# Indirect gathers of a graph kernel's edge loop, issued without a bounds check

### Which function is being tuned?

```python
xs = x[:, :C] @ (W_in2f_s / np.sqrt(C))
xv = jnp.einsum('nci,cf->nfi', x[:, C:].reshape(n, C, 3), W_in2f_v) / np.sqrt(C)
sj = xs[idx_j]
vj = xv[idx_j]
u = r_ij / jnp.linalg.norm(r_ij, axis=-1, keepdims=True)
...
h = shifted_softplus(f_ij @ Wf1 + bf1)
W = (h @ Wf2 + bf2) * rcut_ij[:, None]
...
agg = jax.ops.segment_sum(x_ij, idx_i, num_segments=n)
...
x = x + _L0_gnn_ref(_layernorm(x, axis=-1), src, dst, edge_attr_20, edge_weight, edge_attr_3, ...)
x = x + _L0_ffn_ref(_layernorm(x, axis=-1)[None], ...)[0]
```

### What does the change do?

The two gathers of the edge loop lose the arguments `bounds_check` and `oob_is_err`. The register that held the bound, and the instruction that filled it, go with them. Which rows are gathered, into which buffers, in which order and after which waits is the same.

```diff
                     nc.gpsimd.indirect_dma_start(
                         out=recs[:, q % RING, k, :], out_offset=None, in_=rec_d,
-                        in_offset=bass.IndirectOffsetOnAxis(ap=inv_i[:, t:t + 1], axis=0),
-                        bounds_check=PADDED, oob_is_err=False).then_inc(recs_in[q % RING], 16)
+                        in_offset=bass.IndirectOffsetOnAxis(ap=inv_i[:, t:t + 1], axis=0)).then_inc(recs_in[q % RING], 16)
...
                     nc.gpsimd.indirect_dma_start(
                         out=gath[:, t % GRING, :], out_offset=None, in_=table_d,
                         in_offset=bass.IndirectOffsetOnAxis(
-                            ap=recs[:, q % RING, k, R_DST:R_DST + 1].bitcast(I32), axis=0),
-                        bounds_check=NODES - 1, oob_is_err=False).then_inc(rows_in[t % GRING], 16)
+                            ap=recs[:, q % RING, k, R_DST:R_DST + 1].bitcast(I32), axis=0)).then_inc(rows_in[t % GRING], 16)
```

### What did one profiled run look like?

How to read it: one execution, slowest core, us unless ns; L and a number is a source line. 1 busy time by engine, 2 the same in 40 slices (tenths; PEclk the granted TensorE clock), 3 DMA queues, 4 the chain that set the end, 5 groups by cost and what they waited for, 6 DMA issues and landing times. The chain is left out here.

```text
span 2084.2 us, 29145 instructions
## 1 busy us (share of the span) xinstructions
PE 1558.0 (75%) x7353; PEld 891.9 (43%) x7353; DVE 1167.0 (56%) x3170; ACT 862.0 (41%) x2326; POOL 764.7 (37%) x752
## 2 busy tenths in 40 slices
PE   0377857877877787776776777777778837999997
PEld 0243324443444444443443444444445715555554
DVE  9989936655656556556656656656657652111110
ACT  0278834544544544444544544544444401111111
POOL 0001064554554554554554554554552001121121
PEclk9999978899889888899989888989899957999999
DMA  4210022232332232232232222222223212453421
GB/s 174 112 34 8 1 71 71 80 81 73 80 85 79 73 83 78 80 85 79 75 90 79 70 75 69 70 75 69 70 75 57 97 83 75 117 168 113 146 73 21
DMA packets 62324, 166.59 MB, mean 80 GB/s; under 512 B 14739, under 2 KB 21283, under 8 KB 61637
## 3 DMA queue, kind: packets, MB, share of 16 engines
q0 software_dynamic: 43904, 106.09, 19.9%
q1 hardware_dynamic: 18364, 59.89, 7.9%
HBM read 147.83 MB, written 18.08 MB: 80 GB/s over the span
## 5 line engine op out<-in xcount | busy, mean ns | idle before, releaser
L892 PE MATMUL PS<-prod,oneh 128*64 128x256 f32 x2064 | 554.1, 424 | 95.0 <-DVE region_s L764 61.4
L412 POOL DMA_INDIRECT recs<-rec_d,inv_i x344 | 343.8, 999 | 622.9 <-DVE prod L753 445.6
L506 ACT ACTIVATE oneh<-oneh,recs 128x64 f32<-128x64 f32 x1032 | 283.7, 338 | 599.9 <-DVE oneh L740 437.6
L764 DVE TENSOR_TENSOR region_s<-region_s,PS 128x512 f32 x344 | 236.2, 687 | 527.1 <-remote 368.4
L892 PEld LDWEIGHTS PS<-prod,oneh 128*64 128x64 f32 x2064 | 300.8, 154 | 289.4 <-issue 152.5
L885 PE MATMUL PS<-prod,oneh 128*64 128x256 f32 x1376 | 420.2, 450 | 0.0
L424 POOL DMA_INDIRECT gath<-table_d,recs x344 | 344.3, 1001 | 115.3 <-issue 103.6
L873 PE MATMUL PS<-wf_sb,h_t 128*128 128x512 f32 x688 | 339.4, 624 | 2.9 <-DVE h_t L731 2.9
L864 PE MATMUL PS<-rec_t,wf_sb 128*128 128x128 f32 x688 | 136.7, 360 | 226.8 <-ACT rec_t L486 226.8
L864 PEld LDWEIGHTS PS<-rec_t,wf_sb 128*128 128x128 f32 x688 | 116.5, 255 | 294.8 <-ACT rec_t L486 293.2
L513 ACT COPY PS<-c_rep 128x512 f32<-128x512 f32 x340 | 198.6, 584 | 79.7 <-DVE prod L753 79.2
(11 more groups left out here) (239 smaller groups left out, 1490.2 us busy)
## 6 DMA issues: line engine op xcount, KB each, us to landing
region_r<-wu SPq DMA_DIRECT2D x16, 512.0 KB
region_r<-wd SPq DMA_DIRECT2D x16, 512.0 KB
region_u<-wu SPq DMA_DIRECT2D x16, 512.0 KB, 5.6
region_u<-wd SPq DMA_DIRECT2D x16, 512.0 KB, 6.5
recs<-rec_d,inv_i POOLq DMA_INDIRECT x344
gath<-table_d,recs POOLq DMA_INDIRECT x344
region_u<-rec_in SPq DMA_DIRECT2D x1, 5168.0 KB, 15.6
rec_d<-region_u SPq DMA_DIRECT2D x1, 5168.0 KB
```

Of the source, the lines that this page charges most:

```text
L412: nc.gpsimd.indirect_dma_start(out=recs[:, q % RING, k, :], out_offset=None, in_=rec_d, in_offset=bass.IndirectOffsetOnAxis(ap=inv_i[:, t: ...
L506: last = nc.scalar.activation(oneh[:, slot, 1 + i, :], oneh[:, slot, 0, :], ACT.Copy, scale=recs[:, r, k, R_VEC + i:R_VEC + i + 1])
L764: nc.vector.tensor_tensor(block, block, PS[:, bank, :], ALU.add).then_inc(flushed, 1)
L892: return nc.tensor.matmul(to, oneh[:, slot, 1 + i, :], prod[:, slot, P_Q:P_B + i + 1:1 + i, :], start=i == 0, stop=i == 2, skip_group_chec ...
```

### How long did it take before?

| | |
|---|---|
| median of 3 runs | 2090.99 us (2089.16 to 2096.17) |
| profiled execution, its own time | 2086.57 us |
| profiled execution, span | 2084.2 us |
| PE, DVE, ACT, POOL busy | 75%, 56%, 41%, 37% of the span |
| gathers of records (L412) | 344, busy 343.8 us, 999 ns each |
| gathers of table rows (L424) | 344, busy 344.3 us, 1001 ns each |
| idle time of POOL before L412 | 622.9 us, of which 445.6 us until a product of DVE (L753) |
| idle time of DVE before a flush (L764) | 527.1 us, of which 368.4 us with the releaser "remote" |

### What was expected?

The prediction took POOL's burst of gathers, with VectorE's turn behind it, to bound the edge loop. 2091 us less 10 for the MOVEs and 10 for the check gave 2071 us, between 2030 and 2098.

### Did it help?

Change in run time: +0.69%.

| | before | after |
|---|---|---|
| median | 2092.12 us (2082.84 to 2102.19) | 2109.86 us (2090.85 to 2134.85) |
| ratio, after to before | | 1.0069, 95% interval 1.0050 to 1.0088 |
| profiled execution, its own time / span | 2086.57 / 2084.2 us | 2096.49 / 2094.4 us |
| a gather of records / of rows | 999 / 1001 ns | 947 / 949 ns |
| POOL busy | 37% of the span | 728.4 us, 35% |

The changed kernel is 0.7% slower by the ratio, and 17.7 us (0.8%) by the medians; its executions also spread more widely. The gathers got shorter by 52 ns on average. The profiled execution is one of the quicker ones of the changed kernel.

The account below looks back on a forecast made before the run.

Parts of the forecast that it names:

- The round seems to be the burst plus a fixed rest: Edge loop: each round lasts GpSimd's eight-gather burst plus a fixed wait before VectorE's third flush; 10 ns per gather gives 6.9 us.
- The MOVEs: Register MOVE of 29 ns before each of 688 edge-loop gathers: 20.0 us if all counted, half taken, about 10 us gained.
- The check inside the gather: Bounds comparison within each 1.00 us edge-loop gather: estimated 1 to 2 per cent, 15 ns, so 10 us gained over 688.
- A rival on the slower side: Unchecked gathers take a slower path in POOL's software, 30 ns more each, 20.6 us, time 2112 us; chance of slower 0.16.

### Why was the prediction wrong?

Forecast were 2071 us, some 20 us less; measured were 2109.86 us against 2092.12 us, 0.7% slower. In the edge loop a round of four tiles has eight gathers by GpSimd and four flushes by VectorE; a flush adds TensorE's sums of one tile to the running sums, and waits for TensorE's completion semaphore. The main cause: the time of a round is not set by how long GpSimd takes to issue its eight gathers, but by 1.42 us for which each gather holds back most of TensorE's completion semaphores. Eight gathers hold them until 8 x 1.42 = 11.4 us after the first, with the check and without it. The shorter, unchecked gather issues faster into that same hold. It gains nothing there, and in more rounds the semaphore of the second tile comes later, and short rounds become rarer, which costs more than was saved.

Point by point:

- "The round seems to be the burst plus a fixed rest" is the step that failed: by it every 10 ns off a gather gave 688 x 10 ns = 6.9 us of the kernel's time. The third flush of a round started 1.38 us after the last gather in one round and 1.44 us in the other, and the prediction took this for a tie. The burst became shorter by 0.42 us (from 10.13 to 9.71) and the rest grew by as much (from 1.41 to 1.83 us at the median): the flush stands at 11.5 us after the *first* gather in both kernels, though TensorE's sums were ready 5.7 us earlier. The prediction had itself noted that no row named a semaphore between the flush and GpSimd; the releaser was given as "remote". That was the gap. With half the gathers per round TensorE's batch of semaphores stood at 5.7 us, with 26 at 36.4 us; with a fill of 0.34 us behind each gather, so that they started 1.45 us apart and the burst was longer, the batch dissolved and the kernel became 8% faster (ratio 0.9178, 0.9140 to 0.9217). A shorter fill of 0.19 us behind each, at 1.31 us apart, left batch and time nearly as they were (ratio 1.0024). That a longer burst made a faster kernel proves that the burst's length was not the bound.
- The MOVEs: a gain of 10 us was counted, half of 688 x 29 ns. With the registers filled once ahead of the loop, and the check kept, the kernel took 2086.21 us against 2092.37 us, ratio 0.9963 (0.9944 to 0.9982). That is 6 us for 10, by another way than "half of them": GpSimd's sequencer runs ahead within a burst and hides the MOVEs there. Only the first gather of a round, which waits for a product, started earlier, by 0.08 us (0.77 for 0.85 us behind the product's semaphore), and 81 x 0.08 = 6.5 us.
- The check inside the gather: 15 ns were estimated, and 52 ns were measured (999 to 947 ns). That term was too small by more than a factor of three, and yet worth nothing, as 688 x 52 ns = 36 us of GpSimd's time bought no time of the loop.
- A rival on the slower side gave 2112 us, close to the measured time, but by a mechanism that is refuted: a slower path of the unchecked form. The gathers became shorter. The number was right by chance.
- What cost the 18 us: the kernel with the registers filled once and the check kept took 2086.21 us, and the changed kernel, which differs from it by the check (and two register fills ahead of the loop), took 2109.02 us on the same chip. So the loss comes with the unchecked gather. (A run that was to keep a MOVE before each unchecked gather says nothing on it: its trace has no such MOVE. It took 2115.73 us.) In a profiled execution of the changed kernel that took 2114.2 us, against 2086.6 before, the 81 inner rounds were longer by 24.9 us in all: -6.4 us from usual rounds (15.63 for 15.71 us), +18.9 us from more and longer long rounds, +13.4 us from fewer and less short rounds of 11.7 to 14.95 us, -1.0 us from the rest. In 17 of 80 rounds the second flush started 7.5 us or more after the first gather, against 2 of 80 before, and 11 of these 17 took 16.4 us or longer; TensorE, which has two banks for sums, then stands, and the second layer runs behind the hold. In one such round of 17.87 us the mean granted clock was 0.81, that is partly at 1.2 GHz, in the round before it 0.89.

The profile's row of an indirect gather ends too early to show the hold. The Trainium skill, page "Perfetto Trace Analysis", section "DMA Instruction — SWDGE (GPSIMD)", says that the profiler's end of such an instruction is the moment when the last DSP has finished generating descriptors, and not when the data has moved. The trace agrees: a gather's first data packet comes 1.65 us after its start, 0.7 us after the end of its row. The hold is something else again: after the change the last data packet ended 1.8 us ahead of the batch in the burst of 26 gathers, and 1.4 us after it in the rounds of four. But the end of a gather's row is not the end of its effect, and the prediction took it for that.

What stays open is why single semaphores come through the hold in some rounds and not in others, and so why the unchecked gather loses the short rounds. Shown is that this is touchy: a fill of 0.12 us behind each record gather, which left the gathers 1.25 us apart, made the kernel 6.6% slower (ratio 1.0659, 1.0607 to 1.0712); only the record gathers unchecked cost 0.7% (1.0068, 1.0039 to 1.0097), only the row gathers unchecked 0.2% (1.0021, 1.0001 to 1.0042); unchecked gathers at the old distance of 1.305 us cost 0.2% (1.0024, 1.0007 to 1.0042). These runs stood on two other chips, where the change itself was not run. Pace may have a part in it, and is not the whole rule. Nor does the hold of one gather explain all: with gathers 1.45 us apart the third flush still started 3.0 us after its tile's last matmul. Which part of the chip holds the semaphores stays open too; no run isolated it.

### What carries over to other kernels?

Two intervals that agree to 0.06 us are no tie: before you price a shorter burst, find the semaphore that ends the wait, and measure the wait from the burst's first instruction as well as from its last. Where many indirect gathers are issued back to back beside TensorE work, see if TensorE's semaphores come in a batch at a multiple of the number of gathers; then fewer gathers, or gathers spaced a little wider (1.45 instead of 1.30 us made this kernel 8% faster), are worth much, and a shorter gather is worth nothing or less. When an instruction is added to an experiment, look for it in the trace before its time is read: here a register fill stood in the program and not in what ran. A register that is filled before each instruction costs only where its engine has just waited; fill it once ahead of the loop.

### What did the runs show of the hardware that was not expected?

- Each indirect gather of 128 rows that GpSimd issues holds back most of TensorE's completion semaphores for 1.42 us, whether its own row shows 1.00 or 0.95 us, and whether a gather moves 16 KB or 256 KB: batches at 5.7 us for 4 gathers (all of 256 KB), 11.4 us for 8 (half of each), 36.4 us for 26, the two posts of a tile then 40 ns apart. In the runs on two other chips the batch of 8 stood at 11.4 to 11.6 us. Semaphores of VectorE, ScalarE and GpSimd itself came 0.01 us after the end of their instructions.
- The hold goes on after all engines and the DMA engines have come to rest: for 1.8 us behind the burst of 26 gathers, after the change.
- In a round of either kernel, from 4 us after the first gather until the batch, 95 of 100 of TensorE's recorded posts lie within 0.1 us of a multiple of 0.71 us, half of 1.42; before that they come at other times too.
- With gathers 1.454 us apart no batch forms, though the third flush still starts 3.0 us after its tile's last matmul; at 1.25 to 1.31 us the batch forms, and it starts 5.6 to 6.4 us after.
- The bounds check costs 52 ns inside a gather (999 for 947 ns), and its register's MOVE of 29 ns is hidden except in the first gather behind a wait, which starts 0.08 us later with it.
- Between two gathers GpSimd has a gap of 0.30 us that nothing of the profile explains. A fill of 0.12 us fits into it and adds nothing; behind fills of 0.19 and 0.34 us the gap is 0.16 us.
